# Normalising shared out anew, gate scores straight by token, W2 loaded later, the rows of the recurrence stored by tile

## What was changed

- Normalising: GpSimd takes the tiles before the series for the decay instead of behind it; the tiles of each block are shared out by the tables below. ScalarE computes the second deviation before its first copy of `xnT`.
- Gate scores: a bias product of one row opens the bank, then each tile of 128 tokens (every fourth column of `xnT`) is the stationary operand and the 8 columns of Wg move. The padded Wg, the copy to `lgT` and the transposes by token are gone.
- The split of b2 moves from VectorE to GpSimd.
- W2 is loaded behind the stores of normalised rows; TensorE waits for it only at the third turn.
- The rows `rw` are written tile by tile, so that `project` reads 128 consecutive elements for each stationary operand.
- TensorE computes two more projections before the inversion and loads its registers of expert and slot numbers before it transposes the first gathered rows. Indices of `b1T` and `w2` are taken by expert alone.

```diff
+TANH_AFTER = 2 * NBB
+INV_AFTER = TANH_AFTER + 2
+POOL_TILES = [(0, 1)] * NBB + [(0,)] * NBB
+DVE_TILES = [(3,)] * 2 + [()] * 2 + [(1, 3)] * NBB
+ACT_TILES = [(2,)] * 2 + [(2, 3)] * 2 + [(2,)] * NBB
...
@@ sync: W2 behind the stores
-            sp.dma_start(w2[:, :, :], W2.rearrange("e (c p) d -> p (e c) d", p=P)).then_inc(ld_w2, 16)
             for b in range(BATCH):
...
+            sp.dma_start(w2[:, :, :], W2.rearrange("e (c p) d -> p (e c) d", p=P)).then_inc(ld_w2, 16)
@@ vector, attend: rows stored by tile
+                by_tile = rw[q].rearrange("p (j r) -> p r j", j=TPB)
+                in_time = lambda t, s: t[:, s].rearrange("p (r j) -> p r j", j=TPB)
+                v.scalar_tensor_tensor(out=by_tile[:, 0:P // 2, :], in0=in_time(psG[:, :], lower), scalar=0.5,
+                                       in1=in_time(rden, lower), op0=ALU.mult, op1=ALU.mult).then_inc(dve_step, 1)
...
@@ scalar: order of the head
             deviation(0)
             for k in range(NBB):
                 normalise(k)
+            deviation(1)
             copy_xnT(0)
-            deviation(1)
             copy_xnT(1)
+            normalise(4)
+            normalise(5)
+            copy_xnT(2)
+            normalise(6)
+            normalise(7)
+            copy_xnT(3)
...
@@ tensor: gate scores
             def logits(k):
                 h, j = divmod(k, NBB)
...
+                if j == 0:
+                    t.matmul(psB[h][:, 0:HN * E], all_on[0:1, 0:P],
+                             bg_row[:, :].unsqueeze(1).to_broadcast([1, HN, E]), start=True, stop=False)
                 pe.wait_ge(xnT_ready, k + 1)
-                last = t.matmul(psL[h][:, :], wgpad[:, :, :].rearrange("p j c -> p (j c)")[:, j * P:(j + 1) * P],
-                                xnT[:, h, 1 + j * BLK:1 + (j + 1) * BLK], start=j == 0, stop=j == NBB - 1)
+                for i in range(TPB):
+                    n = j * TPB + i
+                    last = t.matmul(psB[h][:, n * E:(n + 1) * E], every(xnT[:, h, 1 + j * BLK:1 + (j + 1) * BLK], i),
+                                    wg[:, :], start=False, stop=n == HN - 1)
                 if j == NBB - 1:
-                    last.then_inc(logits_ps, 1)
-            def logits_by_token(h):
-                pe.wait_ge(lg_ready, h + 1)
-                for i in range(TPB):
-                    last = t.transpose(psB[h][:, i * P:(i + 1) * P], every(lgT[:, h, :], i), ident[:, :])
-                last.then_inc(gates, 1)
+                    last.then_inc(gates, 1)
@@ tensor: projection
-                    last = t.matmul(S_BANK[q][:, j * P:(j + 1) * P], every(rw[q], j), wT[:, 3, :],
+                    last = t.matmul(S_BANK[q][:, j * P:(j + 1) * P], rw[q][:, j * P:(j + 1) * P], wT[:, 3, :],
                                     start=True, stop=True)
@@ tensor: registers ahead of the rows
-            transpose_rows(0)
             pe.wait_ge(experts_ready, 1)
-            pe.wait_ge(bias_ready, 1)
-            pe.wait_ge(sel_ready, 3)
-            pe.wait_ge(ld_w2, 16)
             experts.fetch_for(0)
             pe.wait_ge(held_ready, 1)
             held.fetch_for(0)
+            transpose_rows(0)
+            pe.wait_ge(bias_ready, 1)
+            pe.wait_ge(sel_ready, 3)
             for n in range(SLOTS):
...
                 if n == LAG:
                     pe.wait_ge(idx_ready, 1)
+                    pe.wait_ge(ld_w2, 16)
```

More of the change, by code:

```diff
@@ L50 @@
 K_CLAMP = 60.0
-INV_AFTER = 2 * NBB
+TANH_AFTER = 2 * NBB
+INV_AFTER = TANH_AFTER + 2
 EARLY = 3 * NBB
@@ L61, with tiles_upto @@
 BK = 3 * BQ
+def tiles_upto(tiles, k):
+    return sum(len(tiles[m]) for m in range(k + 1))
 class Steps:
@@ L130, in mixture_kernel @@
         w2 = sb("w2", [P, E * HC, P])
+        w2_e = w2[:, :, :].rearrange("p (e c) d -> p e (c d)", c=HC)
         wnat = sb("wnat", [P, 4, P])
@@ L133, in mixture_kernel @@
         wg = sb("wg", [P, E])
-        wgpad = sb("wgpad", [P, TPB, P + 32])
-        bgp = sb("bgp", [P, 1])
-        lgT = sb("lgT", [P, BATCH, BLK])
+        bg_row = sb("bg_row", [1, E])
+        tabs = sb("tabs", [P, BATCH * BLK])
         b1_nat = sb("b1_nat", [BQ, P])
@@ L143, in mixture_kernel @@
         b1T = sb("b1T", [P, BQ])
+        b1T_e = b1T[:, :].rearrange("p (e c) -> p e c", c=HC)
         tmix = sb("tmix", [P, 1])
@@ L208, in mixture_kernel @@
         sidx = sb("sidx", [P, NS], I32)
-        lgT_f = lgT[:, :, :].rearrange("p b t -> p (b t)")
-        ecmp, match, rcmp = (lgT_f[:, m * NS * E:m * NS * E + n * E].rearrange("p (n e) -> p n e", e=E)
+        ecmp, match, rcmp = (tabs[:, m * NS * E:m * NS * E + n * E].rearrange("p (n e) -> p n e", e=E)
                              for m, n in enumerate((NS, NS, NT)))
@@ L236, in mixture_kernel @@
         psK = [psY, psH0, psH1]
-        psL = [psH0, psH1]
         psB = [psG, psS]
@@ L272, in mixture_kernel @@
         xm_ready = sem("xm_ready")
-        wg_ready = sem("wg_ready")
         ld_bg = sem("ld_bg")
-        logits_ps = sem("logits_ps")
-        lg_ready = sem("lg_ready")
         eps_ready = sem("eps_ready")
@@ L335, in _ @@
             sp.wait_ge(bias_clear, 1)
-            for j in range(TPB):
-                sp.dma_start(bgp[j * 32:j * 32 + E, :], bg.rearrange("(e o) -> e o", o=1)).then_inc(ld_bg, 16)
+            sp.dma_start(bg_row[:, :], bg.rearrange("(o e) -> o e", o=1)).then_inc(ld_bg, 16)
             sp.dma_start(b1_nat[:, :], b1.rearrange("e (c h) -> (e c) h", h=P)).then_inc(ld_bias, 16)
@@ L344, in _ @@
             sp.dma_start(w1[:, :, :], W1.rearrange("e d h -> d e h")).then_inc(ld_w1, 16)
-            sp.dma_start(w2[:, :, :], W2.rearrange("e (c p) d -> p (e c) d", p=P)).then_inc(ld_w2, 16)
             for b in range(BATCH):
-                sp.wait_ge(xn_pool, NBB * (b + 1))
-                sp.wait_ge(xn_dve, NBB * (b + 1))
-                sp.wait_ge(xn_act, NBB * (b + 1))
+                sp.wait_ge(xn_pool, tiles_upto(POOL_TILES, (b + 1) * NBB - 1))
+                sp.wait_ge(xn_dve, tiles_upto(DVE_TILES, (b + 1) * NBB - 1))
+                sp.wait_ge(xn_act, tiles_upto(ACT_TILES, (b + 1) * NBB - 1))
                 sp.dma_start(xn_v[:, b * NBB:(b + 1) * NBB, :, :],
@@ L390, in _ @@
                             pattern=[[-1, P]], channel_multiplier=1).then_inc(consts, 1)
-            g.memset(bgp[:, :], 0.0)
             g.memset(b2_nat[:, :], 0.0).then_inc(bias_clear, 1)
-            step.link(g.memset(wgpad[:, :, :], 0.0))
             step.link(g.memset(before_q[:, :], 0.0))
@@ L429, in _ @@
             g.memset(zk[:, :], 0.0).then_inc(consts, 1)
-            pool.wait_ge(ld_small, 16 * 2)
-            g.tensor_copy(wgpad[:, :, 0:E], wg[:, :].unsqueeze(1).to_broadcast([P, TPB, E])).then_inc(wg_ready, 1)
+            for k in range(NB):
+                if k % NBB == 0:
+                    pool.wait_ge(ln_ready, k // NBB + 1)
+                for j in POOL_TILES[k]:
+                    n = k * TPB + j
+                    g.tensor_scalar(xn_sb[:, n, :], x_sb[:, n, :], rstd[:, n:n + 1], nbias[:, n:n + 1],
+                                    ALU.mult, ALU.add).then_inc(xn_pool, 1)
             pool.wait_ge(dec_ready, 1)
@@ L444, in _ @@
             g.tensor_tensor(a[:, :], a_exp[:, :], ser[:, :], ALU.add).then_inc(decay_ready, 1)
[L447 to L454, removed]
+            pool.wait_ge(ld_bias, 16 * 4)
+            step.link(g.tensor_copy(b2_part[:, 0, :], b2_nat[:, :]))
+            step.link(g.tensor_tensor(b2_rest[:, 0, :], b2_nat[:, :], b2_part[:, 0, :], ALU.subtract))
+            step.link(g.tensor_copy(b2_part[:, 1, :], b2_rest[:, 0, :]))
+            step.link(g.tensor_tensor(b2_rest[:, 1, :], b2_rest[:, 0, :], b2_part[:, 1, :], ALU.subtract))
+            step.link(g.tensor_copy(b2_part[:, 2, :], b2_rest[:, 1, :]))
+            for j in range(3):
+                rows = slice(j * BQ, (j + 1) * BQ)
+                last = g.tensor_copy(b2_rows[rows, :], b2_part[rows, j, :])
+            last.then_inc(bias_ready, 1)
+            pool.wait_ge(bias_ready, 1)
             def gather(s):
@@ L526, in finish_stats @@
                 dve.wait_ge(ln_ready, h + 1)
-            own_tiles = [n for n in range(NT) if n % TPB == 3]
+            own_tiles = [k * TPB + j for k in range(NB) for j in DVE_TILES[k]]
+            in_first = tiles_upto(DVE_TILES, NBB - 1)
             def normalise_tile():
@@ L534, in normalise_tile @@
                                 ALU.mult, ALU.add).then_inc(xn_dve, 1)
-            def normalise_first_half():
-                if normalised[0] < len(own_tiles) // 2:
-                    normalise_tile()
             def mix_shifted(k):
@@ L557, in _ @@
             finish_stats(0, go_on=stats_tile)
-            for _ in range(len(own_tiles) // 4):
+            for _ in range(in_first):
                 normalise_tile()
@@ L562, in _ @@
             step.link(last)
-            finish_stats(1, go_on=normalise_first_half)
+            finish_stats(1, go_on=lambda: None)
```

(82 more changed lines are left out.)

## What the kernel has to compute

```python
xn = layernorm(x)                                  # x: (2, 2048, 128)
xm = xn * time_mix + shift(xn) * (1 - time_mix)
k = exp(minimum(xm @ Wk.T, 60)); v = xm @ Wv.T; r = xm @ Wr.T
# per channel, a decaying sum over earlier tokens; the token itself is weighted exp(time_first)
s = (sigmoid(r) * wsum(k * v) / (wsum(k) + 1e-16)) @ Wo.T
top1 = argmax(xn @ Wg + bg, axis=-1)               # Wg: (128, 8)
h = relu(xn @ W1[e] + b1[e])                       # W1: (8, 128, 512)
g = silu(h @ W2[e] + b2[e]) for e = top1 of the token
out = x + s * g
```

## Where the time went without the edit

| what | value |
| --- | --- |
| time, median of 3 runs | 156.64 us (156.6 to 156.76) |
| the profiled execution's own time | 157.53 us |
| its span | 155.7 us |
| mean granted TensorE clock | 0.968 |
| busy share of TensorE / VectorE / ScalarE / GpSimd | 93% / 79% / 66% / 65% |
| one-line view of the clock in 40 slices | full, but half in slices 13 and 14 (about 46.7 to 54.5 us) |
| chain that ended last, share of TensorE | 76% |

### Profiler output for the unedited kernel

One profiled execution on the slowest core, in us unless ns is written; L12 is line 12 of the kernel. 1 busy time (PEld: TensorE's weight loads), 2 busy tenths in 40 slices (PEclk: granted clock), 3 DMA queues, 4 the chain that ended last, 5 costly groups with the idle time before them and its releaser, 6 DMA issues.

```text
span 155.7 us, 3350 instructions
## 1 busy us (share of the span) xinstructions
PE 144.2 (93%) x954; PEld 116.5 (75%) x954; DVE 123.2 (79%) x262; ACT 102.5 (66%) x295; POOL 101.2 (65%) x149
## 2 busy tenths in 40 slices
PE   7997989999669999999999999999999999999950
PEld 2443555454266787877889999999999999999950
DVE  1599897699999999999999999999999900004970
ACT  1955887697536967767878777777766667613810
POOL 7979870001877778777787777877787776620840
PEclk9999999999955999999999999999999999999995
DMA  4871999950643533434435555455545541119973
GB/s 84 289 244 37 349 347 290 373 229 0 216 137 108 178 122 126 160 121 148 159 120 189 183 175 187 168 192 179 176 172 179 194 148 57 34 37 288 370 284 136
DMA packets 15810, 27.98 MB, mean 180 GB/s; under 512 B 2953, under 2 KB 3521, under 8 KB 15793
## 3 DMA queue, kind: packets, MB, share of 16 engines
q1 hardware_dynamic: 12944, 23.10, 42.6%
q0 software_dynamic: 2272, 4.66, 10.6%
q10 hardware_dynamic: 576, 0.01, 0.2%
HBM read 10.78 MB, written 6.75 MB: 113 GB/s over the span
## 4 chain that ended last, share of the span: by engine, by line
PE 76%; DMA 5%; POOL 5%; DVE 5%; issue 2%; ACT 2%; ACTq 1%; DVEq 0%
PE ps L1064 24%; PE ps L1047 23%; PE ps L1079 10%; PE ps L989 9%; PE ps L948 3%; DMA wg<-in_L_ffn_Wg 3%; PE ps L1038 3%; DMA xg<-xn_rows,gidx 2%; PE ps L939 2%; POOL ser L441 2%; DVE ohlo L607 2%; PE ps L1059 1%; POOL xn_sb L452 1%; PE ps L957 1%; ACT lgT L805 1%
## 5 line engine op out<-in xcount | busy, mean ns | idle before, releaser
L460 POOL DMA_INDIRECT xg<-xn_rows,gidx x32 | 34.5, 1079 | 25.3 <-DVE gidx L658 15.8
L467 POOL DMA_INDIRECT g_rows<-gout,sidx x39 | 42.4, 1086 | 12.9 <-issue 9.8
L1047 PE MATMUL ps<-xn_sb,w1e 128*128 x312 | 43.0, 283 | 0.0
L857 ACT ACTIVATE ohhi_hidif<-ps,b1T 128x128 f32<-128x128 f32 x104 | 29.8, 368 | 16.1 <-PE ps L1047 16.1
L1047 PEld LDWEIGHTS ps<-xn_sb,w1e 128*128 128x128 f32 x312 | 39.6, 199 | 0.1
L1064 PE MATMUL ps<-w,ohhi_hidif 128*128 x208 | 28.7, 281 | 0.0
L1064 PEld LDWEIGHTS ps<-w,ohhi_hidif 128*128 128x128 f32 x208 | 25.3, 192 | 2.5 <-issue 2.3
L989 PE MATMUL ps<-xmT,wT 128*128 128x512 f32 x48 | 24.3, 620 | 0.0
L748 DVE TENSOR_TENSOR kT<-ps,kT 128x512 f32<-128x512 f32 x8 | 5.5, 691 | 19.2 <-ACT kT L917 17.9
L857 ACT ACTIVATE hidT<-ps,b1T 128x128 f32<-128x128 f32 x52 | 14.9, 371 | 7.0 <-PE ps L1047 7.0
L1079 PE MATMUL ps<-wT,xnT 128*128 128x128 f32 x64 | 15.1, 397 | 0.0
(11 more groups left out here) (165 smaller groups left out, 219.9 us busy)
## 6 DMA issues: line engine op xcount, KB each, us to landing
w1e<-w SPq DMA_DIRECT2D x39, 256.0 KB
x_sb<-in_L_attn_x SPq DMA_DIRECT2D x8, 256.0 KB, 5.6
w<-in_L_ffn_W SPq DMA_DIRECT2D x1, 2048.0 KB, 9.3
xn_rows<-xn_sb SPq DMA_DIRECT2D x2, 1024.0 KB, 12.3
kT<-g_rows SPq DMA_DIRECT2D x8, 256.0 KB, 4.4
out_x<-kT SPq DMA_DIRECT2D x8, 256.0 KB, 2.8
g_rows<-gout,sidx POOLq DMA_INDIRECT x39, 2.6
xg<-xn_rows,gidx POOLq DMA_INDIRECT x32, 2.9
```

The costliest lines, as they stand in the source:

```text
L460: g.indirect_dma_start(xg[j][:, :], None, xn_rows, bass.IndirectOffsetOnAxis(gidx[:, s:s + 1], 0)).then_inc(gathered[j], 16)
L467: g.indirect_dma_start(g_rows, bass.IndirectOffsetOnAxis(sidx[:, s:s + 1], 0), gout[j][:, :], None).then_inc(scattered[j], 16)
L857: last = s.activation(hidT[n % DEEP][:, cols], psH[n % DEEP][:, cols], ACT.Relu, bias=b1T[:, bass.ds(experts.of(n) * HC + c, 1)])
L1047: last = t.matmul(psH[n % DEEP][:, cols], w1e[n % W1_RING][:, cols], xgT[:, bass.ds(held.of(n), 1), :].rearrange("p o t -> p (o t)"), star ...
```

## Timing with the edit

The kernel now needs 8.3% more time.

The changed kernel takes 169.99 us (median of 9 runs, 169.10 to 170.42) where the kernel before took 156.70 us in the same sessions: a ratio of 1.083, 95% interval 1.079 to 1.087, so 13.3 us slower. The profiled execution took 169.47 us, its span is 167.6 us, and the mean granted clock fell from 0.968 to 0.886.

A forecast was written before the change was run, and what follows sets the result against it. TensorE was taken to set the pace: gate scores until the first expert turn, 39 full turns, then projection and output. 156.6 - 1.1 + 5.6 + 1.0 + 1.1 - 1.2 = 162.0 us; forecast 161.8, 8 in 10 between 155.8 and 168.

The forecast's parts named there:

- The granted clock may fall to half, which would cost several us more: TensorE clock where the array moves little: might halve, costing several us more; no term in the sum.
- The same strided load for only 8 columns, 0.234 us a pass: Gate scores: each pass pays the strided weight load, so a block's 8 passes take 1.9 us against 0.97.
- The way to the other side: Gate scores: strided load only some 0.15 us, scores ready about 28.7 us, kernel 155.6 us; chance of faster by over 0.2% 0.21.
- The scores end at about 34.0 us: Gate scores on TensorE: from 16.1 us, blocks, bias products and transposes end at about 34.0 against 28.4 us before; +5.6 us.
- Wo, Wk, Wv, Wr are transposed only behind the scores, about 1 us: Head, after gate scores: these weights are transposed and copied only then, adding about 1 us.
- Two more projections hold the inversion up by 1.1 us: Head, before the inversion: two extra projections on TensorE delay it by about 1.1 us.
- The register loads give back 1.2 us: Before the second gathered row: register loads, part of a 2.95 us gap, give back about 1.2 us.
- The faster projection gives 1.1 us at the output: Kernel end: projection stored by tile ends some 7 us earlier, but only VectorE's last 1.11 us wait goes; -1.1 us.

## Review

### Why the prediction was wrong

The direction was right and so was the price of the new scores at full clock. The sum came to 162.0 us and the forecast was 161.8, at most 168; 169.99 us was measured.

The main cause of the measured outcome is the new gate scores, by two costs on the same 64 passes (a pass is one matmul instruction; two make a float32 product). With the new scores alone, the kernel before took 169.29 us, a ratio of 1.075. Their stationary operands are strided (every fourth column), which costs 0.233 us a pass instead of 0.11, and with only 8 columns moving the granted TensorE clock falls to half from 20 to 44 us, right through the transposes and the first projections. Taken away one after the other in the changed kernel, with 128 columns moving past the same strided operands it took 164.8 us (ratio 1.047 instead of 1.083, so the clock is about 3.6% or 5.6 us), and with consecutive operands as well 157.37 us (ratio 0.999, so the stride is about 4.8% or 7.5 us). Together that is the whole 13 us. Taken in the other order the shares differ: consecutive operands with 8 columns moving gave 166.79 us, a ratio of 1.058, since at half clock a consecutive load slows to about 0.2 us a pass. All four pairs of layout and width were run, and the clock fell early in both with 8 columns and in neither with 128.

Step by step:

- "The granted clock may fall to half, which would cost several us more": this is the step that failed. The fall was named and, without a reason, given nothing in the sum; it cost 5.6 of the 8 us by which the sum was short. Between 20 and 44 us four transposes took 0.95 instead of 0.44 us and six projection passes 5.49 instead of 2.84 us; the ranking products began at 43.8 us instead of 38.7 us with 128 columns moving. The upper bound of 168 just had room for that; what went beyond it is in the steps below. The Trainium skill, in the page "TensorE: Matmul & The Clock Gate", section "What's actually happening", says that the gate follows how busy TensorE has been. By the busy column of this profile, in which the ends of matmuls are modelled, the trace does not show that: it reads 2.00 of 2.00 us in the stretches before and after the fall.
- "The same strided load for only 8 columns, 0.234 us a pass": right. The projection of before, 64 passes in 14.95 us, told the price of the load, and the scores paid it: 3.73 us for 16 passes at full clock. The way to the other side, some 0.15 us a pass because half of the price was contention with the moving operand, falls with it. The Trainium skill, in the page "SBUF — State Buffer", section "Door 1: The DMA port swizzle", says that consecutive accesses to one 16-byte line run at full bandwidth and a step to a new line is penalised; every fourth float32 is a step of 16 bytes, and the trace agrees in direction, 0.233 against 0.11 us.
- "The scores end at about 34.0 us": nearly right at full clock, where they ended at 34.8 us with 128 columns moving; 0.3 us of the difference is that they start at 16.4 us and not at 16.1. In the changed kernel it was 36.7 us, 28.4 us before.
- "Wo, Wk, Wv, Wr are transposed only behind the scores, about 1 us": right. At full clock 1.1 us lie between the last score and the first projection, before it was 0.2. With 128 columns moving the ranking products ended 7.4 us later than before, where 6.6 had been summed for the scores and this.
- "Two more projections hold the inversion up by 1.1 us": right, with 0.9 us measured. With the old scores in the changed kernel VectorE has the gather indices 7.1 instead of 6.2 us after the ranking products.
- "The register loads give back 1.2 us": right. From the landing of the second gathered row to its transpose TensorE took 0.14 instead of 1.33 us. But 0.6 of it was lost in a place that the sum had no term for: GpSimd started its first gather 0.86 instead of 0.29 us after the indices were there. Why is open.
- "The faster projection gives 1.1 us at the output": wrong in its effect. The passes took 7.3 instead of 15 us and VectorE's wait before its last product went, so that VectorE was done 15.7 instead of 17.0 us after the projection's start. But SyncE's last wait for TensorE's sequencer rose from 1.3 to 2.5 us, and the stretch to the end of the span went only from 20.7 to 20.5 us. With the old scores in the changed kernel it was even 21.8 us, as VectorE waited 1.4 us for ScalarE there, behind a read of the gate's rows from HBM of 5.4 us. That the longer last wait is due to TensorE's idle and slow state was tried and refuted: kept busy at full clock to 153 us, it left the wait at 2.5 us (159.51 us, ratio 1.017). Its cause is open.

Put together, 162.0 us and 5.6 for the clock, 0.8 for the end of the scores, 0.6 at GpSimd and 1.1 for the output, less 0.2 for the cheaper extra projections, come to 169.9 us. That this meets the measured time so closely is in part luck, as each term is known to some tenths of a us.

With the scores of before, the rest of the change took 159.15 us, a ratio of 1.011. So even without the main cause it was a small loss, not the gain of 1 us that the sum had for it. In its trace the first expert turn starts 1.5 us later than before: the ranks are 1.3 us later (the first copy of the transposed tokens comes 0.7 us later, behind the second deviation, and TensorE waits 0.5 us for a later copy), the two extra projections cost 0.9 and GpSimd's start 0.6, against 1.2 from the register loads and 0.1 in the transpose. From the first turn on it takes the same as before (111.2 against 111.0 us), the longer last wait included. These edits were not run one by one.

### What to carry to other kernels

Before a wide product is turned round to make a small one, price a pass by its weight load as well as by the columns that move: a pass in the same trace with the same layout of its stationary operand tells it. Then ask what the granted clock will do, and give that case its own time in the range; moving more columns than needed, with zeros in them, can be free behind a slow load, and here it was worth 5.6 us. It was not enough: 164.8 us is still slower than the wide product of before; only with consecutive operands as well was the loss gone. When two costs hide behind each other, as a strided load and a slow clock do, undo both at once as well as each alone.

### What the runs showed of the hardware

- A pass with a strided weight load did not slow with the clock: eight took 1.77 to 2.04 us at full and 1.65 to 1.97 us at half clock in the changed kernel. With a consecutive load it did: 0.11 us a pass at full clock (1.84 us for 16, with 128 columns moving), 0.20 us at half (3.21 us for 16, with 8).
- TensorE can be busy by the profile all the time and still lose its clock: with 8 columns moving it fell at 20 us, with 128 columns moving at the same pace of passes it did not fall before the wait for the gathered rows.
- Once down, the clock stayed down through 18 us of scores and transposes, and came back at 44 us; from 38.3 us TensorE had been on passes of 512 columns.
- The last wait of SyncE for TensorE's sequencer was 1.3 and 1.5 us in the two kernels without the rest of the change and 2.5 us in the six with it, the strided or consecutive projection among what differs; with TensorE at half clock to the end and at full clock it was 2.5 us alike.
